# Preparing a graph kernel's gathered edge windows one round ahead

**Profile.** The page is one execution under the profiler, slowest core; times in us unless marked ns, Lnnn a source line. Parts: engine busy times, 40 slices in busy tenths (PEclk is TensorE's granted clock), DMA queues, the critical chain, the costliest instruction groups (busy, mean ns, idle before and its releaser), DMA issues.

```text
span 551.5 us, 12528 instructions
## 1 busy us (share of the span) xinstructions
PE 389.5 (71%) x3866; PEld 327.8 (59%) x3866; DVE 405.8 (74%) x926; ACT 256.6 (47%) x659; POOL 173.6 (31%) x213
## 2 busy tenths in 40 slices
PE   2255899546899999999999676340049999999200
PEld 1153787334699999999988576340047677777100
DVE  3999966699788888888656877769944556555196
ACT  0797069447455555555500133371046667777100
POOL 4136036540000000000000107767707888555300
PEclk9998579866699999999999755555569999999755
DMA  6911000038667665755692202222435777965396
GB/s 213 376 46 31 1 2 0 11 81 179 121 120 121 122 120 121 121 121 121 120 280 86 86 13 88 107 97 87 169 64 124 133 136 153 139 143 112 122 392 214
DMA packets 145864, 67.46 MB, mean 122 GB/s; under 512 B 122683, under 2 KB 138753, under 8 KB 145677
## 3 DMA queue, kind: packets, MB, share of 16 engines
q1 hardware_dynamic: 136012, 52.53, 40.6%
q0 software_dynamic: 5760, 14.14, 8.1%
q10 hardware_dynamic: 4032, 0.03, 0.9%
HBM read 21.18 MB, written 18.76 MB: 72 GB/s over the span
## 4 chain that ended last, share of the span: by engine, by line
PE 49%; DVE 20%; SPq 10%; issue 8%; DMA 6%; ACT 3%; POOL 2%; POOLq 0%; DVEq 0%; ACTq 0%
PE bank L1385 25%; SPq L542 8%; PE bank L1403 5%; PE bank L1371 4%; PE bank L1498 3%; DMA arena<-arena 3%; PE bank L1339 3%; PE bank L1510 3%; PE bank L1443 2%; DVE X L1294 2%; DVE X L1296 2%; DVE second L907 2%; SPq L464 2%; PE bank L1361 1%; POOL dispatched_rows L683 1%
## 5 line engine op out<-in xcount | busy, mean ns | idle before, releaser
L1385 PE MATMUL bank<-arena 128*128 128x256 f16 x1250 | 150.5, 274 | 1.9 <-DMA arena<-arena 1.9
L1385 PEld LDWEIGHTS bank<-arena 128*128 128x128 f16 x1250 | 118.9, 98 | 15.5 <-issue 2.1
L762 ACT ACTIVATE arena<-bank 128x400 f16<-128x400 f32 x200 | 88.1, 508 | 82.8 <-PE bank L1403 77.3
L1498 PE MATMUL bank<-arena 128*128 128x128 f16 x672 | 61.8, 228 | 28.4 <-DMA arena<-dispatched_rows 25.5
L1056 DVE SCALAR_TENSOR_TENSOR X<-bank,rsdown,X 128x256 f32<-128x256 f32 x125 | 58.0, 479 | 31.8 <-PE bank L1385 31.8
L1498 PEld LDWEIGHTS bank<-arena 128*128 x672 | 49.0, 99 | 41.2 <-issue 31.2
L692 POOL DMA_INDIRECT expert_rows<-arena x56 | 57.0, 1018 | 45.3 <-DVE arena L1275 34.5
L1403 PE MATMUL bank<-second,arena 128*128 128x100 f16 x800 | 57.5, 221 | 16.9 <-DVE second L1047 11.8
L1403 PEld LDWEIGHTS bank<-second,arena 128*128 128x128 f16 x800 | 49.3, 105 | 22.4 <-ACT arena L762 11.5
L1266 DVE SCALAR_TENSOR_TENSOR arena<-arena 128x256 f16<-128x256 f32 x56 | 28.7, 514 | 46.1 <-ACT arena L834 43.5
L1047 DVE TENSOR_TENSOR arena<-iotah,second 128x2048 f16<-128x2048 f16 x50 | 60.8, 1215 | 1.5 <-PE bank L1403 1.4
(11 more groups left out here) (276 smaller groups left out, 519.8 us busy)
## 6 DMA issues: line engine op xcount, KB each, us to landing
arena<-expert_rows SPq DMA_DIRECT2D x5, 1280.0 KB, 12.3
arena<-in_L_ffn_w SPq DMA_DIRECT2D x16, 256.0 KB, 6.3
second<-in_L_ffn_w SPq DMA_DIRECT2D x16, 256.0 KB, 3.9
X<-in_x SPq DMA_DIRECT2D x4, 768.0 KB
out<-X SPq DMA_DIRECT2D x4, 640.0 KB
dispatched_rows<-arena SPq DMA_DIRECT2D x9, 130.0 KB
arena<-in_L_ffn_b SPq DMA_DIRECT2D x1, 1024.0 KB, 5.7
arena<-dispatched_rows SPq DMA_TRANSPOSE x56
```

Of the source, the lines that this page charges most:

```text
L762: act.activation(CNT[:, t % 2, :].rearrange("p (a d) -> p a d", a=NT)[:, :, g * SD:(g + 1) * SD], bank[g % CB][:, 0:NT * SD].rearrange("p ...
L1385: last = mm(half_slot(n), AT[:, d % (2 * BT), c * BT + q, :], H[:, s, d, :], start=(j == 0 and s == 0), stop=(j == BT - 1 and s == 1))
L1498: last = mm(bank[j % HB][:, f * P:(f + 1) * P], wparts[:, bass.ds(expert[j], 1), 0, sw, k * D + f * P:k * D + (f + 1) * P].rearrange("p e ...
```

**Starting point.**

| | before |
|---|---|
| median of three runs | 553.25 us (553.09 to 553.95) |
| the profiled execution | 553.2 us, span 551.5 us |
| VectorE busy | 405.8 us (74%) |
| TensorE matmul busy | 389.5 us (71%) |
| ScalarE busy | 256.6 us (47%) |
| granted TensorE clock, mean | 0.825 |

**Task.**

```python
def _L0_gnn_ref(x, W, edge_index):
    N = x.shape[0]
    loops = jnp.arange(N, dtype=edge_index.dtype)
    src = jnp.concatenate([edge_index[0], loops])
    dst = jnp.concatenate([edge_index[1], loops])
    deg = jax.ops.segment_sum(jnp.ones_like(src, dtype=x.dtype), src, num_segments=N)
    deg_rsqrt = jax.lax.rsqrt(deg)
    vals = deg_rsqrt[src] * deg_rsqrt[dst]
    h = x @ W.T
    msgs = vals[:, None] * h[dst]
    return jax.ops.segment_sum(msgs, src, num_segments=N)
...
x = x + _L0_gnn_ref(_layernorm(x, axis=-1), L0_gnn_W, edge_index)
x = x + _L0_ffn_ref(_layernorm(x, axis=-1)[None], L0_ffn_router_w, L0_ffn_w1, L0_ffn_b1, L0_ffn_w2, L0_ffn_b2)[0]
```

**Patch.** The preparation of a window moves from the head of a round into a function that is called twice: once between the degrees and the feature loop, for the first round, and once in each round at step 26 of 31 (counted from 0), for the round behind it. The turning of the windows on TensorE moves in the same way, to another pair of PSUM banks in the first call. The call at the end of a round is also made in the last round, where nothing reads its result. The queue that loads the expert weights now waits for this last preparation.

```diff
             sp.wait_ge(s_cnt, R * NS + CF)
+            sp.sem_inc(s_turn, 1)
+            sp.wait_ge(s_vr, R * KR + KR)
...
+            def prepare_windows(k, b):
+                def rlink(ins, n):
+                    ins.then_inc(s_vr, 1)
+                    dve.wait_ge(s_vr, k * KR + n)
+                pair = lambda a: a.unsqueeze(2).to_broadcast([P, NG, 2])
+                rlink(dve.tensor_scalar(startc[:], startc[:], float(WIN), float(EP), ALU.add, ALU.min), 1)
+                dve.wait_ge(s_wg, k * (16 * NH) + 16 * NH)
+                dve.tensor_copy(startI[:], startc[:]).then_inc(s_idx, 1)
+                dve.wait_ge(s_wt, k + 1)
+                dve.tensor_copy(winI[:, 0:4 * P], bank[b][:, 0:4 * P])
+                rlink(dve.tensor_copy(winI[:, 4 * P:NG], bank[b + 1][:, 0:NG - 4 * P]), 2)
+                dve.tensor_scalar(lowwI[:], winI[:], P - 1, None, ALU.bitwise_and)
+                rlink(dve.tensor_scalar(keywI[:], winI[:], 7, None, ALU.arith_shift_right), 3)
+                rlink(dve.tensor_tensor(keyf[:], keywI[:], gbase[:], ALU.subtract), 4)
+                rlink(dve.tensor_scalar(keyf[:], keyf[:], float(2 * COLS), -1.0, ALU.min, ALU.max), 5)
+                dve.tensor_copy(low2[:], pair(lowwI[:]))
+                rlink(dve.tensor_copy(key2[:], pair(keyf[:])), 6)
...
             dve.wait_ge(s_rs, 1)
+            prepare_windows(0, 5)
             with dve.Fori(0, NT // 5 - 1) as i:
...
             with dve.Fori(0, R) as r:
-                def rlink(ins, n):
-                    ins.then_inc(s_vr, 1)
-                    dve.wait_ge(s_vr, r * KR + n)
-                pair = lambda a: a.unsqueeze(2).to_broadcast([P, NG, 2])
-                rlink(dve.tensor_scalar(startc[:], startc[:], float(WIN), float(EP), ALU.add, ALU.min), 1)
-                dve.wait_ge(s_wg, r * (16 * NH) + 16 * NH)
-                dve.tensor_copy(startI[:], startc[:]).then_inc(s_idx, 1)
                 dve.wait_ge(s_wt, r + 1)
-                dve.tensor_copy(winI[:, 0:4 * P], bank[2][:, 0:4 * P])
-                rlink(dve.tensor_copy(winI[:, 4 * P:NG], bank[3][:, 0:NG - 4 * P]), 2)
-                dve.tensor_scalar(lowwI[:], winI[:], P - 1, None, ALU.bitwise_and)
-                rlink(dve.tensor_scalar(keywI[:], winI[:], 7, None, ALU.arith_shift_right), 3)
-                rlink(dve.tensor_tensor(keyf[:], keywI[:], gbase[:], ALU.subtract), 4)
-                rlink(dve.tensor_scalar(keyf[:], keyf[:], float(2 * COLS), -1.0, ALU.min, ALU.max), 5)
-                dve.tensor_copy(low2[:], pair(lowwI[:]))
-                rlink(dve.tensor_copy(key2[:], pair(keyf[:])), 6)
                 dve.wait_ge(s_sqrt, 2)
...
                 for t in range(NT, NT + SHIFT):
                     ab, c = chunk_at(t)
+                    if t == NT + 1:
+                        prepare_windows(r + 1, 2)
                     for q in range(BT):
                         accumulate(ab, c, q)
...
+            def turn_windows(k, b):
+                pe.wait_ge(s_wg, k * (16 * NH) + 16 * NH)
+                for h in range(NH):
+                    n = min(P, NG - h * P)
+                    last = pe.transpose(bank[b + h // 4][:, h % 4 * P:h % 4 * P + n], wrows[0:n, h, :], identf[0:n, 0:n])
+                last.then_inc(s_wt, 1)
             pe.wait_ge(s_wTc, 3)
+            turn_windows(0, 5)
             pe.wait_ge(s_rounds, 1)
...
             with pe.Fori(0, R) as r:
-                pe.wait_ge(s_wg, r * (16 * NH) + 16 * NH)
-                pe.wait_ge(s_cc, r * NS + CB)
-                for h in range(NH):
-                    n = min(P, NG - h * P)
-                    last = pe.transpose(bank[2 + h // 4][:, h % 4 * P:h % 4 * P + n], wrows[0:n, h, :], identf[0:n, 0:n])
-                last.then_inc(s_wt, 1)
                 for t in range(NT + SHIFT):
+                    if t == NT + 1:
+                        pe.wait_ge(s_cc, r * NS + (NS + CB))
+                        turn_windows(r + 1, 2)
                     step(r, t)
```

More of the change, by code:

```diff
@@ L394, in gnn_moe @@
         DCUT = (4, 7, 12)
+        KR = 6
         HR = 5
@@ L1015, in _ @@
             R = dve.value_load(roundsI[0:1, 0:1], min_val=1, max_val=MAXR)
-            KR = 6
             with dve.Fori(0, R) as r:
-                def rlink(ins, n):
-                    ins.then_inc(s_vr, 1)
-                    dve.wait_ge(s_vr, r * KR + n)
-                pair = lambda a: a.unsqueeze(2).to_broadcast([P, NG, 2])
-                rlink(dve.tensor_scalar(startc[:], startc[:], float(WIN), float(EP), ALU.add, ALU.min), 1)
-                dve.wait_ge(s_wg, r * (16 * NH) + 16 * NH)
-                dve.tensor_copy(startI[:], startc[:]).then_inc(s_idx, 1)
-                dve.wait_ge(s_wt, r + 1)
-                dve.tensor_copy(winI[:, 0:4 * P], bank[2][:, 0:4 * P])
-                rlink(dve.tensor_copy(winI[:, 4 * P:NG], bank[3][:, 0:NG - 4 * P]), 2)
-                dve.tensor_scalar(lowwI[:], winI[:], P - 1, None, ALU.bitwise_and)
-                rlink(dve.tensor_scalar(keywI[:], winI[:], 7, None, ALU.arith_shift_right), 3)
-                rlink(dve.tensor_tensor(keyf[:], keywI[:], gbase[:], ALU.subtract), 4)
-                rlink(dve.tensor_scalar(keyf[:], keyf[:], float(2 * COLS), -1.0, ALU.min, ALU.max), 5)
-                dve.tensor_copy(low2[:], pair(lowwI[:]))
-                rlink(dve.tensor_copy(key2[:], pair(keyf[:])), 6)
+                dve.wait_ge(s_wt, r + 1)
                 dve.wait_ge(s_sqrt, 2)
```

**Estimate beforehand.** One round was taken as a chain from VectorE's prepared windows, TensorE pacing its last steps; -7.1 + 3.3 + 3.1 = -0.7 us, less a few tenths for the gather, gave no change: 553.0 us, range 550.0 to 556.3.

**Effect.** The edit cost 0.51% of the run time.

The changed kernel took 555.79 us (median of 13 runs, 552.65 to 557.97), the kernel before 553.16 us on the same chip (median of 13, 551.69 to 554.10). The ratio is 1.0051, 95% interval 1.0035 to 1.0068: slower by 2.6 us by the medians, 1.9 to 3.8 us by the interval. The profiled execution of the changed kernel took 555.47 us, span 553.7 us, against a span of 551.5 us before, so that the two traces, 2.2 us apart, hold the difference.

What follows compares the result with a forecast made beforehand.

Steps and rivals of the forecast that it cites:

- The head of the round: Before the first one-hot rows: VectorE's work from 105.05 to 112.18 us goes away, -7.1 us.
- The feature loop: Ahead of the features: the preparation starts the first split 3.4 us later; loop nearly full, so +3.3 us; turning hidden.
- strongest way to the other side: TensorE's two stalls lower its clock, or the gather slows first transposes, 3 us together: 556 us; chance of slower 0.31.
- The end of the round: Last steps: TensorE turns windows, 1.0 us, then waits 2.1 us for VectorE's preparation and an addition: +3.1 us.
- The late load of the expert weights: Expert weights are loaded later, but long before they are used; no cost counted.
- The gather: Start of the round: now overlapping the first transposing DMAs, it may take back a few tenths of a us.

Runs made afterwards that it cites:

- the gap filled: Ten f16 matmuls put in TensorE's 2.30 us gap, against the kernel with the end preparation alone: 556.53 us, ratio 1.0050 to the kernel before.

**Why the prediction was wrong.**

The forecast was no change, a sum of -0.7 us with a few tenths given back. The time rose by 2.6 us (ratio 1.0051, 1.0035 to 1.0068), and between the two traces by 2.2 us. The step that failed is the cost of the moved preparation in the feature loop: 3.3 us in the sum, 5.98 us in the trace.

**The main cause of the slowdown** is the preparation at the end of the round. These inputs have one round only, so its result is never read, yet it stops TensorE: 0.99 us for turning windows and a gap of 2.30 us behind four aggregates. From the first aggregate behind the last counts to the layer norm it was 37.42 us before and 40.83 us after, 3.41 us more. With that preparation alone added the kernel took 556.56 us, 3.6 us over the 552.93 us of the kernel before on the same chip; with it left out and the preparation for the first round still moved ahead of the features it took 551.44 us, 1.5 us under. The two make +2.1 of the +2.6 us. That cost was in the forecast at nearly its size; what the forecast had too low, so that the sum came out as a small gain, is the cost in the feature loop.

**The head of the round: right.** The one-hot rows were to start right behind the features instead of 7.1 us later. The last split and the first one-hot rows stood 8.15 us apart before and 0.86 us after, 7.29 us less.

**The feature loop: the term that was mis-sized.** The prediction let the first split come 3.4 us late, found the loop nearly full and counted 3.3 us. In the trace the first split came 4.59 us later, counted from the last matmul of the degrees (4.73 to 9.32 us), and the last split ended 5.98 us later (32.66 to 38.64 us). That the preparation delays the split, and through it TensorE's transpose, was right. Two things were missing.

- The preparation was costed by its durations at the head of the round, where GpSimd did nothing that slowed it. Between the degrees and the features, GpSimd adds to X beside it: the last two casts took 1.40 and 1.51 us instead of 0.99 each, three additions 3.95 us instead of 0.73 us each. With the additions held back until the preparation was done, the casts took 0.99 us again, and the stage was 1.02 us shorter. Between the last cast and the first split 0.52 us passed, where the rows by which the preparation was costed have 0.14 us behind that cast (112.04 to 112.18). The Trainium skill (page "SBUF — State Buffer", section "SBUF: two separate sides") says that GpSimd and, for some of its instructions, VectorE use one shared pair of SBUF ports, which the instruction that starts first holds to its end while the other engine is blocked. The trace comes near that: two casts and three additions would take 4.2 us one after the other (2 x 0.99 + 3 x 0.73), and the additions took 3.95 us from first to last, with the casts inside that time. That the additions slowed the casts is shown; that it was by these ports is not.
- A wait of 3.89 us on TensorE was counted as its own length alone. Behind it the granted clock fell from 1.00 (2.4 GHz) to means of 0.66 and 0.77 over six microseconds, part of them at 1.2 GHz, the next two tiles came 2.16 and 1.56 us apart instead of about 1.1 us, and that cost 1.5 us more. With sixteen matmuls without use in the wait, and the first five tiles written out ahead of the loop for them, the clock stayed at 1.00, the tiles came 1.12 and 1.08 us apart, the stage was 1.52 us shorter, and the kernel took 553.93 us, 1.0 us over the kernel before instead of 2.6. The Trainium skill (page "TensorE: Matmul & The Clock Gate", section "Part 1: The HAM clock gate") says that a monitor sets the array's clock to 1.2 or 2.4 GHz by how busy TensorE has been; the rows agree with that. The prediction had named a lowered clock as its strongest way to the other side, but left it out of the sum.

With both costs taken away and the end preparation left out, the kernel took 547.66 us, 5.7 us under the kernel before; 4.0 us had been expected. By the ratios of the times the first preparation alone gains 1.8 us on the kernel before, and on the changed kernel the filled wait gains 2.2 us and the held additions 1.3 us. That is 5.3 us together, each uncertain by 0.8 us or more, so the times show no clear surplus. Between the traces with and without the two costs the changed stage is only 1.9 us shorter, as the twelve matmuls used here ran 1.0 us past the wait. A further 2.75 us of their difference lie between the first one-hot rows and the last counts, where the program was the same, and 2.74 of them in the first three transposing DMAs; why these were shorter stays open.

**The end of the round: right in kind, near in size.** 3.1 us were forecast (1.0 of turning, 2.1 of waiting), 3.41 us were measured, 0.99 of turning and 2.30 of waiting in them. Some of the nearness is luck: the preparation was done 6.75 us after the turning began, earlier than the 7.1 us of the forecast, and VectorE then stood idle for 0.48 us before its first addition, which was not counted. Here too the clock can fall: in one trace, that of the end preparation alone, it stood at 0.54 and 0.60 for four microseconds behind the gap, and the same 210 matmuls took 24.76 us instead of 23.10 us. In four other traces with the same preparation the clock held, in one of them with the gap filled.

**The rest.** The late load of the expert weights cost nothing that shows: the experts took 240.6 us before and after. The gather that now runs beside the first transposing DMAs was expected to take back a few tenths. The stage from the first one-hot rows to the last counts grew by 0.53 us, and its first three transposing DMAs took 17.36 us instead of 16.74; but over eight traces that stage lies between 159.6 and 162.4 us, so a cost of the gather is not shown.

**What to carry to other kernels.**

A block of work that is moved has the price of its new place: look who runs beside it there, as two engines that do not wait for each other by semaphore can still slow one another (here casts of 0.99 us took 1.40 and 1.51 us). When moved work makes TensorE wait for some microseconds, add to the wait what the granted clock may lose behind it, here 1.5 us for a wait of 3.89 us. Work for a next round that may not exist is free only where its engine has room and nobody waits behind it; in the last steps here, where TensorE sets the pace and has four free buffers of 1.1 us each, a block of 6 us on VectorE was not hidden.

**What was not expected of the hardware.**

The clock's answer to a gap is not the same each time: behind 2.30 us without a matmul it stayed at 1.00 in three traces and fell to means of 0.54 and 0.60 over four microseconds in one; behind 2.90, 3.69 and 3.89 us in the feature loop it fell each time. And the transposing DMAs at the head of the round, the same in number and size, took 5.39 us on the chain of waits for the first in one kernel and 7.06 us in another, with the same gather beside them; that scatter is more than some of the costs sought here. In the three traces where GpSimd had issued the last of the gather before they began, the first took 6.32 to 6.35 us.
